# The first feed-forward network of a decoder megakernel, written out with four bank sets, a per-block maximum and a third of its products on GpSimd

## What was changed

The weight preparation gets a scope of its own, so that its three PSUM banks are free afterwards. The hardware loops are written out. The up loop has four pairs of PSUM banks and four SiLU tiles in place of two; the last of the three quantizing operations moves from DVE to ACT; of the three products per step the third is made on GpSimd, for which ACT first copies and scales `up` from PSUM to SBUF. The maximum is taken on DVE block by block, one step behind, and only 8 columns are left to reduce at the end. The down loop has three buffers for the quantized values, four PSUM banks, and scales its output two steps behind the quantizing.

```diff
-            gu = [[up.ps(f"{n}{i}", [128, 512]) for n in ("gate", "up")] for i in range(2)]
+            su = up.sb("up_scaled", [128, 2, 512])
+            gu = [[up.ps(f"{n}{i}", [128, 512]) for n in ("gate", "up")] for i in range(4)]
...
                 @block.tensor
+                    for k in range(3 * N):
+                        t, i = divmod(k, 3)
+                        if i == 0:
+                            pe.wait_ge(whole, t + 1)
+                        if k >= 4:
+                            before_t, before_i = divmod(k - 4, 3)
+                            if before_i < 2:
+                                pe.wait_ge(h_done, 2 * before_t + before_i + 1)
                             else:
+                                pe.wait_ge(up_copied, before_t + 1)
...
                 @block.scalar
+                        nc.scalar.activation(xq[:, t % 2, :], qa[:, t % 2, :], ACT.Copy, bias=-MAGIC).then_inc(whole, 1)
...
+                        nc.scalar.activation(sg[:, k % 4, :], gu[k % 4][0][:, :], ACT.Silu, scale=both[:, i:i + 1]) \
+                            .then_inc(silu_done, 1)
+                        if i == 2:
+                            if t >= 2:
+                                act.wait_ge(third_done, t - 1)
+                            nc.scalar.activation(su[:, t % 2, :], gu[k % 4][1][:, :], ACT.Copy, scale=both[:, 5:6]) \
+                                .then_inc(up_copied, 1)
+                            if t + 2 < N:
+                                make_whole(t + 2)
...
                 @block.vector
+                    def raise_highest(t):
+                        dve.wait_ge(h_done, 2 * t + 2)
+                        dve.wait_ge(third_done, t + 1)
+                        nc.vector.tensor_reduce(highest[:, t:t + 1], hid[:, :, t * 512:(t + 1) * 512], AX.XY, ALU.max,
+                                                apply_absolute_value=True).then_inc(raised, 1)
+
+                    for t in range(N):
+                        product(t, 0)
+                        if t + 2 < N:
+                            quantize(t + 2)
+                        product(t, 1)
+                        if t:
+                            raise_highest(t - 1)
+                    raise_highest(N - 1)
+                    dve.wait_ge(raised, N)
+                    nc.vector.tensor_reduce(mx[:, 0:1], highest[:, :], AX.X, ALU.max).then_inc(scaled, 1)
+                    dve.wait_ge(all_max, 2)
...
+                @block.gpsimd
+                def _(pool):
+                    for t in range(N):
+                        pool.wait_ge(silu_done, 3 * t + 3)
+                        pool.wait_ge(up_copied, t + 1)
+                        nc.gpsimd.tensor_tensor(hid[:, 2, t * 512:(t + 1) * 512], sg[:, (3 * t + 2) % 4, :], su[:, t % 2, :],
+                                                ALU.mult).then_inc(third_done, 1)
+                    pool.wait_ge(scaled, 2)
+                    nc.gpsimd.partition_all_reduce(amax[:, 1:2], mx[:, 0:1], 128, REDUCE_MAX).then_inc(all_max, 1)
 
         with Scope(nc, "l0_down") as dn:
-            qa = dn.sb("rounded", [128, 2, 3, 512])
-            hq = dn.sb("h_whole", [128, 2, 3, 512], BF16)
+            qa = dn.sb("rounded", [128, 3, 3, 512])
+            hq = dn.sb("h_whole", [128, 3, 3, 512], BF16)
             out = dn.sb("out", [128, 2, G, 128])
-            o_ps = [dn.ps(f"out{i}", [128, 512]) for i in range(2)]
+            o_ps = [dn.ps(f"out{i}", [128, 512]) for i in range(4)]
...
+                    for t in range(N + 2):
+                        if t < N:
+                            quantize(t)
+                        if t >= 2:
+                            scale_out(t - 2)
```

More of the change, by code:

```diff
@@ L3591, in l0_ffn @@
         start_loads(sc, dict(prepare_pool=fill, dma=dma), before)
[L3594 to L3652, removed]
@@ new lines, in l0_ffn, with _, then @@
+        with Scope(nc, "l0_weights") as ws:
+            w_ps = [ws.ps(f"w_t{i}", [128, 512]) for i in range(3)]
+            with nc.Block() as block:
+                @block.gpsimd
+                def _(pool):
+                    pool.wait_ge(scaled, 1)
+                    nc.gpsimd.partition_all_reduce(amax[:, 0:1], mx[:, 0:1], 128, REDUCE_MAX) \
+                        .then_inc(all_max, 1)
+                @block.scalar
+                def _(act):
+                    act.wait_ge(b["loaded"], 16 * b["loads"])
+                    nc.scalar.activation(clip[:, :], clip[:, :], ACT.Sigmoid).then_inc(clipped, 1)
+                @block.tensor
+                def _(pe):
+                    pe.wait_ge(prep, 5)
+                    for m in range(9):
+                        last = nc.tensor.transpose(w_ps[m // 4][:, (m % 4) * 128:(m % 4) * 128 + 128], wi[:, m, :],
+                                                   c["ident"][:, :])
+                    last.then_inc(turned, 1)
+                    pe.wait_ge(diag_made, 1)
+                    nc.tensor.matmul(w_ps[2][:, 256:384], c["ones"][:, :], diag[:, :], start=True, stop=True) \
+                        .then_inc(turned, 1)
+                @block.vector
+                def _(dve):
+                    dve.wait_ge(zeroed, 1)
+                    nc.vector.tensor_reduce(mx[:, 0:1], c["nT"][:, :], AX.X, ALU.max, apply_absolute_value=True) \
+                        .then_inc(scaled, 1)
+                    dve.wait_ge(b["loaded"], 16 * b["loads"])
+                    count = [0]
+                    def then(ins):
+                        count[0] += 1
+                        ins.then_inc(prep, 1)
+                        dve.wait_ge(prep, count[0])
+                    nc.vector.tensor_reduce(sw[:, 0:6], wn[:, 0:6, :], AX.X, ALU.max, apply_absolute_value=True)
+                    then(nc.vector.tensor_reduce(sw[:, 6:7], wn[:, 6:9, :], AX.XY, ALU.max, apply_absolute_value=True))
+                    then(nc.vector.tensor_scalar(sw[:, :], sw[:, :], 1.0 / QMAX, 1e-37, ALU.mult, ALU.max))
+                    then(nc.vector.reciprocal(isw[:, :], sw[:, :]))
+                    for m in range(9):
+                        last = nc.vector.tensor_scalar(wi[:, m, :], wn[:, m, :], isw[:, min(m, 6):min(m, 6) + 1], MAGIC,
+                                                       ALU.mult, ALU.add)
+                    then(last)
+                    then(nc.vector.tensor_scalar(wi[:, :, :], wi[:, :, :], MAGIC, None, ALU.subtract))
+                    nc.vector.tensor_scalar(diag[:, :], c["ident"][:, :], sw[:, 6:7], None, ALU.mult).then_inc(diag_made, 1)
+                    dve.wait_ge(turned, 2)
+                    for m in range(3):
+                        n = (4, 4, 1)[m]
+                        last = nc.vector.tensor_copy(w_t[:, 4 * m:4 * m + n, :], w_ps[m][:, 0:n * 128]
+                                                     .rearrange("p (n f) -> p n f", f=128))
+                    nc.vector.tensor_copy(down_scale[:, :], w_ps[2][:, 256:384])
+                    dve.wait_ge(clipped, 1)
+                    dve.wait_ge(all_max, 1)
+                    then(nc.vector.tensor_tensor(act_scale[:, 0:1], clip[:, 0:1], amax[:, 0:1], ALU.mult))
+                    then(nc.vector.tensor_scalar(act_scale[:, 0:1], act_scale[:, 0:1], 1.0 / QMAX, None, ALU.mult))
+                    then(nc.vector.reciprocal(inv_scale[:, 0:1], act_scale[:, 0:1]))
+                    then(nc.vector.tensor_scalar(both[:, :], sw[:, 0:6], act_scale[:, 0:1], None, ALU.mult))
@@ L3655, in l0_ffn @@
+        highest = sc.sb("highest", [128, N])
         with Scope(nc, "l0_up") as up:
@@ L3657, in l0_ffn @@
             xq = up.sb("x_whole", [128, 2, 512], BF16)
-            sg = up.sb("silu", [128, 2, 512])
-            gu = [[up.ps(f"{n}{i}", [128, 512]) for n in ("gate", "up")] for i in range(2)]
[L3660 to L3666, removed]
+            sg = up.sb("silu", [128, 4, 512])
+            su = up.sb("up_scaled", [128, 2, 512])
+            gu = [[up.ps(f"{n}{i}", [128, 512]) for n in ("gate", "up")] for i in range(4)]
+            rounded, clipped_, whole, filled, silu_done, h_done, up_copied, third_done, raised = (
+                up.semaphore(n) for n in ("rounded", "clipped", "whole", "filled", "silu_done", "h_done", "up_copied",
+                                          "third_done", "highest_made"))
             up.begin()
@@ L3670, in _ @@
                 def _(pe):
[L3671 to L3675, removed]
-                            else:
[L3677 to L3682, removed]
@@ L3683, in _ @@
-                    pairs(pe, body)
+                    for k in range(3 * N):
[6 more added lines that the diff above has]
+                                pe.wait_ge(h_done, 2 * before_t + before_i + 1)
+                            else:
+                                pe.wait_ge(up_copied, before_t + 1)
+                        for w in range(2):
+                            last = nc.tensor.matmul(gu[k % 4][w][:, :], w_t[:, 3 * w + i, :], xq[:, t % 2, :],
```

(49 more changed lines are left out.)

126 lines of the change are left out of this document (47 added, 79 removed).

## What the kernel has to compute

```python
def _act_fake_quant(x, clip_factor):
    scale = jax.nn.sigmoid(clip_factor) * jnp.max(jnp.abs(x)) / QMAX
    return jnp.clip(_ste_round(x / scale), -QMAX - 1.0, QMAX) * scale
...
xq = _act_fake_quant(x, clip_x[0])
gate = jnp.einsum('bsh,ih->bsi', xq, _weight_fake_quant(w_gate))
up = jnp.einsum('bsh,ih->bsi', xq, _weight_fake_quant(w_up))
h = _act_fake_quant(jax.nn.silu(gate) * up, clip_down[0])
...
x = x + _L0_ffn_ref(_layernorm(x, axis=-1), ...)
```

## Where the time went without the edit

| what | us |
|---|---|
| median of 3 executions (3072.71 to 3074.12) | 3072.87 |
| the profiled execution's own time | 3074.3 |
| its span in the trace | 3072.5 |
| PE, DVE, ACT, POOL busy in the span | 2578.0, 1726.8, 1272.6, 1022.8 |
| up loop: first DVE operation to the end of the last product | 529.58 to 584.15 |
| maximum over the hidden tensor on DVE | 584.47 to 597.42 |
| down loop: first DVE operation to the end of the last addition | 600.01 to 638.50 |

### Profiler output for the unedited kernel

How to read it: one execution, slowest core, us unless ns; L and a number is a source line. 1 busy time by engine, 2 the same in 40 slices (tenths; PEclk the granted TensorE clock), 3 DMA queues, 4 the chain that set the end, 5 groups by cost and what they waited for, 6 DMA issues and landing times. The chain is left out here.

```text
span 3072.5 us, 74420 instructions
## 1 busy us (share of the span) xinstructions
PE 2578.0 (84%) x25425; PEld 2088.7 (68%) x25429; DVE 1726.8 (56%) x4329; ACT 1272.6 (41%) x3959; POOL 1022.8 (33%) x1320
## 2 busy tenths in 40 slices
PE   4998796376999999999764789989995996997796
PEld 3776785055677777777654667776884885776685
DVE  2555486654566666666566546664443894554434
ACT  2443343344444444444333345552452662443253
POOL 2000542035222232232324234444543452001654
PEclk8999897578999999999877989998997998997798
DMA  1000000003000000000200000011331000001333
GB/s 50 2 0 1 12 1 8 0 4 107 1 0 0 0 0 0 0 0 0 57 1 5 14 9 1 1 47 56 103 88 37 1 0 3 2 0 42 101 109 87
DMA packets 108175, 73.20 MB, mean 24 GB/s; under 512 B 19087, under 2 KB 101232, under 8 KB 107731
## 3 DMA queue, kind: packets, MB, share of 16 engines
q1 hardware_dynamic: 99795, 53.96, 6.2%
q0 software_dynamic: 8192, 16.79, 1.8%
HBM read 42.15 MB, written 28.57 MB: 23 GB/s over the span
## 5 line engine op out<-in xcount | busy, mean ns | idle before, releaser
L1520 POOL TENSOR_TENSOR l_xattn_probs<-l_xattn_probs,l_xattn_rsum 128x820 f32<-128x820 f32 x128 | 198.7, 1553 | 509.6 <-DVE l_xattn_rsum L1727 509.6
L1682 ACT ACTIVATE l_xattn_probs<-l_xattn_scores,l_xattn_neg_max 128x205 f32<-128x205 f32 x512 | 214.6, 431 | 169.5 <-DVE l_xattn_neg_max L1720 169.5
L1735 DVE COPY l_xattn_probs_t<-l_xattn_pt 103x512 f32<-103x512 f32 x256 | 175.4, 685 | 64.4 <-PE l_xattn_pt L1606 64.4
L2712 DVE TENSOR_TENSOR l_ffn_hidden<-l_ffn_silu,l_ffn_up 128x256 f32<-128x256 f32 x184 | 77.5, 421 | 184.4 <-ACT l_ffn_silu L2540 181.3
L1606 PE MATMUL l_xattn_pt<-ident,l_xattn_probs 128*103 128x128 f32 x1024 | 167.0, 286 | 4.5 <-DVE l_xattn_probs_t L1735 2.9
L1606 PEld LDWEIGHTS l_xattn_pt<-ident,l_xattn_probs 128*103 128x103 f32 x1024 | 127.0, 168 | 43.7 <-issue 43.4
L2540 ACT ACTIVATE l_ffn_silu<-l_ffn_gate 128x256 f32<-128x256 f32 x184 | 70.7, 384 | 195.5 <-PE l_ffn_up L2451 195.5
L2352 POOL DMA_INDIRECT mix_in<-l_ffn_tokens,l_ffn_row_of x128 | 123.2, 962 | 85.3 <-DVE l_ffn_row_of L2619 47.8
L1720 DVE TENSOR_REDUCE l_xattn_neg_max<-l_xattn_scores 128x4 f32<-128x820 f32 x128 | 129.3, 1010 | 38.7 <-PE l_xattn_scores L1592 38.4
L1623 PEld LDWEIGHTS l_xattn_o<-l_xattn_probs_t,l_xattn_v 103*64 103x64 f32 x2048 | 109.2, 136 | 60.3 <-issue 55.9
L1623 PE MATMUL l_xattn_o<-l_xattn_probs_t,l_xattn_v 103*64 103x128 f32 x2048 | 140.1, 279 | 0.7 <-DVE l_xattn_heads_out_t L1743 0.7
(11 more groups left out here) (746 smaller groups left out, 7185.1 us busy)
## 6 DMA issues: line engine op xcount, KB each, us to landing
mix_out<-l_ffn_sorted SPq DMA_DIRECT2D x20, 512.0 KB, 3.3
l_ffn_sorted<-mix_in SPq DMA_DIRECT2D x12, 512.0 KB, 5.5
mix_in<-zeros SPq DMA_DIRECT2D x10, 512.0 KB, 5.3
l_ffn_sorted<-mix_in SPq DMA_DIRECT2D x8, 448.0 KB, 6.8
mix_in<-l_ffn_tokens,l_ffn_row_of POOLq DMA_INDIRECT x128, 2.2
l_ffn_sorted<-mix_in SPq DMA_DIRECT2D x8, 256.0 KB, 2.9
mix_out<-l_ffn_sorted SPq DMA_DIRECT2D x8, 192.0 KB, 2.0
out<-x_tokens SPq DMA_DIRECT2D x2, 640.0 KB, 4.4
```

Of the source, the lines that this page charges most:

```text
L1520: nc.gpsimd.tensor_tensor(P[:, u, :, 0:NK], P[:, u, :, 0:NK], rsum[:, u, :].unsqueeze(2).to_broadcast([128, 4, NK]), ALU.mult) \
L1682: last = nc.scalar.activation(P[:, u, hh, 0:NK], S_ps[:, u % 2, eo, jj * NK:(jj + 1) * NK], ACT.Exp, bias=nmax[:, u % 2, eo, jj:jj + 1], a ...
L1735: nc.vector.tensor_copy(PT[:, u % 2, pair, :], PT_ps[0:KH, :]).then_inc(turned_copied.sem, 1)
```

## Forecast, written ahead of the run

The prediction took the up loop to be bound by the PE to ACT to DVE handoff with two bank pairs, not by an engine. It summed 28 - 13 + 6.5 = 21.5 us saved, so 3051 us, range 3040 to 3062.

## On the chip

The changed kernel takes 3037.29 us (median of 4 executions, 3032.79 to 3045.2) against 3073.49 us of the kernel before timed beside it. The profiled execution has a span of 3035.4 us, 37.1 us less than before.

What follows compares the result with a forecast made beforehand.

Steps and rivals of the forecast that it cites:

- the charge of 13 us: Between the two all-reduces: GpSimd's two added changeovers cost 5 us at the first product and 8 us before the all-reduce.
- Handoff and not an engine is the bound of the up loop: Up loop: the PE to ACT to DVE handoff with two bank pairs binds; DVE waits 17.1 us for the SiLU.
- DVE sets the pace: Up loop with four bank pairs: about 4.3 us per step, eight steps and a 5.3 us head make 40 us, 28 less.
- GpSimd's product hides: Up loop: GpSimd's product, 1.26 us by its addition of the same size, was expected to hide.
- The maximum over blocks: Up loop on DVE: a maximum over 1536 columns per step, an eighth of 13.0 us, so 1.65 us.
- The down loop: Running two steps ahead hides most of DVE's 7.3 us wait: about 32 us instead of 38.5, 6.5 less.
- The strongest way to end slower: Changeovers cost the full 16 us each, DVE's steps stretch 1.2 us: 42 back against 34 gained, near 3080 us; slower 0.03.

## Review

### Why the prediction was right or wrong

The direction and the bottleneck were right, and the time missed the range by 3 us: 3051 us forecast with 3040 to 3062, 3037.29 measured. The step that failed is the charge of 13 us (5 for a late first product, 8 ahead of the second all-reduce) for GpSimd's changeovers between plain operations and the all-reduce; the trace shows 3.2 us.

**The main cause of the gain** is that DVE no longer waits for the round trip from its product to PE, ScalarE and back. Its wait for the SiLU was 24.1 us in 24 products and is 3.3 us after the change, and the stretch from the start of the up loop to the maximum falls from 68.0 to 38.3 us, 29.75 of the 34.7 us by which the network became shorter. The runs take this apart, each step with before's division of work among the engines until the last:

| what | stretch, us | gain |
|---|---|---|
| before: hardware loop, waits for whole steps, two bank pairs | 68.03 | |
| written out, the same waits and banks | 56.66 | 11.4 |
| each wait for the very product that frees the bank pair | 50.70 | 6.0 |
| four bank pairs in place of two (and with them a higher granted clock) | 40.64 | 10.1 |
| conversion on ScalarE, a maximum per block, a third of the products on GpSimd (the change) | 38.28 | 2.4 |

Each gain holds in this order, with the steps above it in place. Of the first 11.4 us, four table loads of 1.28 us stood in ScalarE's part of the trip, one in each passage of the hardware loop; written out there is one, which is done while DVE still quantizes. That is 5.1 us. Of the other 6.3 us, 5.2 are shorter trips: before's take 3.02 and 2.98 us, for example from the product at 537.87 to that at 540.89; written out with the same waits, and at the same granted clock of 0.50, they take 2.67 and 2.60 us, with the hop from SiLU to product 0.72 us in place of 0.90. The loops held a semaphore increment after each wait and register arithmetic around it. That these make the 0.4 us per trip was not run by itself.

One trip in the trace before, in order of time (products on DVE, the fill on PE, the SiLU on ScalarE):

```profile
537.87 0.75 DVE L3719 SCALAR_TENSOR_TENSOR l_ffn_hidden<-l_up_up,l_ffn_both_scales,l_up_silu 128x512 f32 x1 [1.57 <-ACT l_up_silu L3695]
...
538.77 0.59 PE L3680 MATMUL l_up_gate<-l_up_x_whole,l_ffn_w_t 128*128 128x512 bf16 x1 [1.97 <-DVE l_ffn_hidden L3719]
...
539.15 0.63 PE L3680 MATMUL l_up_up<-l_up_x_whole,l_ffn_w_t 128*128 128x512 bf16 x1
...
539.99 1.49 ACT L3695 ACTIVATE l_up_silu<-l_up_gate,l_ffn_both_scales 128x512 f32<-128x512 f32 x2 [2.35 <-PE l_up_up L3680]
...
540.89 1.57 DVE L3719 SCALAR_TENSOR_TENSOR l_ffn_hidden<-l_up_up,l_ffn_both_scales,l_up_silu 128x512 f32 x2 [0.72 <-ACT l_up_silu L3695]
```

DVE is idle in it but for the quantizing, and there were two such trips in a step.

**Handoff and not an engine is the bound of the up loop:** right, as above. But the prediction gave the gain to the four bank pairs alone. They gave 10.1 us, taken last, and by an estimate up to 3.5 of these can be TensorE's granted clock, which was 0.50 in the loop with two pairs and rose to 1.00 with four (a fill reached its SiLU in 0.64 us in place of 1.08). Writing out and exact waits gave 17.3, which it had not counted, and the two are partly the same gain: in the changed division of work, with quantizing and maximum between the products, two bank pairs in place of four lengthen the stretch by only 2.2 us (to 40.5).

**DVE sets the pace, 4.3 us per step, 40 us in all, 28 saved:** right in sum (38.3 us, 29.75 saved), partly by luck, with the terms off on both sides. The head takes 4.5 us (5.3 had been reckoned; with the conversion left on DVE it was 3.3, for there the one table load of 1.28 us runs while DVE quantizes, and in the changed kernel ScalarE converts first and loads then), the first step, which has no maximum, 2.88 us, the second 3.92 us with everything in it, and the four after it 4.77 us. The excess in those four is GpSimd: the second quantizing operation of DVE takes 1.37 us while GpSimd multiplies and 0.43 us else. With the third product back on DVE it takes 0.43 us in every step, and with two bank pairs, where GpSimd's product falls beside other operations, also. So "GpSimd's product hides" was wrong: it held DVE for 0.9 us in each of four steps. That operation works from SBUF to SBUF and ends 0.28 us after GpSimd's product does (548.58 against 548.30); why it is held no run shows. DVE never waited for PE there: from 555 us to the end of the stretch the granted clock was 0.50 and DVE was busy for 13.18 of 13.25 us. DVE's reduction (1.74 us) and its products from PSUM (0.74 us) keep their length beside GpSimd's product.

**The maximum over blocks:** its 1.65 us per step were right (1.74), and it was not counted as free. With the maximum back in one pass after the loop the stretch is 40.95 us, 2.7 us more, and the network is 0.9 us shorter all the same, since the pass covers GpSimd's changeover (DVE then waits 0.55 us for the all-reduce in place of 3.72).

**The charge of 13 us for changeovers: wrong, and the reason for the miss.** I read the idle times of 10.2 us and 16.7 us without a releaser as the length of a changeover. They contain waiting for data: of the 10.1 us before the first all-reduce in the changed trace 8.7 had passed when DVE's maximum was there, and of the 16.7 us before the first addition in the old one 9.2. That first all-reduce starts 5.8 us after DVE's first operation of the same block of the program (514.96), and 5.9 us after it in the kernel before (519.86 against 513.93), which fits a changeover that begins with the block; no run tests it. Between the end of the last product and the second all-reduce lie 5.80 us, and nothing else was missing for the last 3.3 of them: that is the length that the trace shows in this direction, and with two bank pairs it is 5.82 us. The profile gives the 5.80 us to "issue"; what GpSimd does in them no run shows. With no product on GpSimd between the two all-reduces, the second starts 0.10 us after its data. What it costs depends on where it stands. Ahead of the first product 15.87 us lie between it and the all-reduce, in which PE and ScalarE start the loop: that product came up to 0.7 us late and nothing waited for it, so 0 us in place of 5. Ahead of the second all-reduce, 2.5 of the 5.8 us ran beside the last two reductions: 3.2 us in place of 8. In before's down loop the first addition came 7.5 us after DVE's first output, with the loop's own instructions in that time. What filled it no run shows by itself; with nothing but these additions written out, the first of them starts 0.09 us after that output and the down loop falls from 38.5 to 34.5 us.

**The down loop:** 6.5 us forecast, 8.2 measured. The prediction named only the two steps of lead. With nothing but GpSimd's additions written out the loop is already 4.0 us shorter. The other 4.2 us are the lead, the buffers and the writing out of the other engines' loops together, which no run separates: DVE's waits for PE and ScalarE, 4.6 us with the additions alone written out, are 1.8 us, for PE at the end.

**The sum**, forecast as 28 - 13 + 6.5 = 21.5 us, with measured terms: 29.75 - 3.2 + 8.2 + 0.7 us at the entry of the up loop make 35.4 us, and the medians give 36.2. Of the 14.7 us by which the forecast was short, 9.8 are the changeovers.

The strongest way to end slower, near 3080 us, had two parts: two changeovers of 16 us each in full on the path, and GpSimd stretching each of DVE's steps by 1.2 us. Both exist in small: the changeover costs 3.2 us in place of 32, and GpSimd stretches four of the steps by 0.9 us. With the third product back on DVE both go, and the network takes 72.1 us in place of 74.2.

### What to carry to other kernels

Before adding buffers to a loop that is bound by a round trip, look at what each wait really waits for: here a counter compared by whole steps cost 6.0 us, a table load in each passage of a hardware loop 5.1 us, and depth, with the higher granted clock that came with it, 10.1 us, and depth was worth only 2.2 us once other work of the waiting engine stood between its turns. Work moved to GpSimd was paid for twice here, by DVE's second quantizing operation, 0.9 us longer in each of four steps, and by the wait for the all-reduce, 3.2 us longer; a third of the products there was a loss of 2.1 us in the network. An idle time without a releaser is not a length (8.7 of the 10.1 us ahead of the first all-reduce had passed when its data came): ask when the data was there and what stood ahead of the wait.

### What the runs showed of the hardware that was not expected

- The second all-reduce starts 5.80 and 5.82 us after GpSimd's last product in two kernels (the changed one and that with two bank pairs), with its data there 3.31 and 3.77 us before the start. With 13.39 us between them, in the kernel with the single maximum pass, it started 0.14 us after its data. The other way the first addition came 7.5 us late in a hardware loop and 0.09 us after its data when written out; the first product came up to 0.7 us late in the changed kernel (1.2 us with the single maximum pass), and nothing waited for it.
- A DVE `tensor_scalar` of 512 columns from SBUF to SBUF took 1.37 us in place of 0.43 beside a GpSimd product, in four steps of the changed kernel, and DVE's reduction and its products from PSUM kept their 1.74 and 0.74 us.
- In the hardware loop ScalarE's table was loaded again in each of four passages (at 532.66, 545.97, 559.25 and 572.54), 1.28 us each, though the loop uses only one function; written out, it is loaded once (at 532.45 in the changed kernel).
- TensorE's granted clock stayed at 0.50 in the up loop of the kernels with two bank pairs, where PE filled two pairs and then waited (from 0.57 us in the changed division of work to 2.46 us in the kernel before), and rose to 1.00 with four pairs (from 535 to 540 in the changed kernel, from 535 to 556 with the old division of work), where it filled four and more one after another. In the changed kernel it fell back to 0.50 by 545 us, with PE waiting for DVE between its fills, and DVE lost nothing by it: from 555 us on it was busy for 13.18 of 13.25 us. With the third product back on DVE it was 0.78 and 0.91 in the two stretches of 5 us from 530 to 540 and 0.50 after them.
